# Attention scores from two float32r parts, with the matmul for a row maximum and the matmul for a score in opposite row halves of TensorE

**Profile.** The page is one execution under the profiler, slowest core; times in us unless marked ns, Lnnn a source line. Parts: engine busy times, 40 slices in busy tenths (PEclk is TensorE's granted clock), DMA queues, the critical chain, the costliest instruction groups (busy, mean ns, idle before and its releaser), DMA issues.

```text
span 1717.1 us, 24877 instructions
## 1 busy us (share of the span) xinstructions
PE 1574.2 (92%) x7476; PEld 772.8 (45%) x7476; DVE 1080.4 (63%) x1819; ACT 814.1 (47%) x1440; POOL 349.8 (20%) x247
## 2 busy tenths in 40 slices
PE   4677798988999999999999999999998999999996
PEld 2243474433674222222222222222224688888885
DVE  6744475416888888888888888888315624343433
ACT  1233230144445777677767777777860222222221
POOL 6344300021012666667600000000000000000000
PEclk8887799999999999999999999999999999999998
DMA  8000010168845444333433333321056300101010
GB/s 267 5 5 5 15 60 25 49 202 246 219 168 147 94 94 83 89 83 80 94 59 57 57 59 58 52 41 23 9 153 180 133 0 1 50 0 49 0 49 25
DMA packets 98437, 132.45 MB, mean 77 GB/s; under 512 B 10912, under 2 KB 53024, under 8 KB 98272
## 3 DMA queue, kind: packets, MB, share of 16 engines
q1 hardware_dynamic: 91256, 105.37, 25.0%
q0 software_dynamic: 6912, 25.17, 4.9%
q10 hardware_dynamic: 136, 0.28, 0.1%
HBM read 92.25 MB, written 38.54 MB: 76 GB/s over the span
## 4 chain that ended last, share of the span: by engine, by line
PE 75%; issue 8%; DVE 8%; POOL 3%; ACT 3%; DMA 2%; SPq 1%; DVEq 0%; ACTq 0%; POOLq 0%
PE psum L1449 15%; PE psum L1326 14%; PE psum L1439 12%; PE psum L1509 10%; PE psum L1522 5%; PE psum L1315 3%; PE psum L1488 2%; PE psum L1368 2%; PE psum L1357 1%; PE psum L1359 1%; PE psum L1358 1%; ACT probs L745 1%; POOL rstd L551 1%; PE psum L1231 1%; DVE mx L1002 1%
## 5 line engine op out<-in xcount | busy, mean ns | idle before, releaser
L1002 DVE TENSOR_REDUCE mx<-psum 128x1 f32<-128x512 f32 x1024 | 639.4, 683 | 141.3 <-PE psum L1326 139.4
L745 ACT ACTIVATE probs<-psum 128x512 f32<-128x512 f32 x1024 | 531.8, 603 | 195.2 <-PE psum L1439 195.2
L1326 PE MATMUL psum<-kst,qst 96*128 96x512 bf16 x1024 | 385.6, 384 | 26.5 <-DVE nml L1016 8.6
L1439 PE MATMUL psum<-qst,kst 98*128 98x512 bf16 x1024 | 383.8, 382 | 7.5 <-ACT probs L745 6.6
L1449 PE MATMUL psum<-probs,vg 128*32 128x512 f32 x2048 | 272.5, 604 | 0.1
L1326 PEld LDWEIGHTS psum<-kst,qst 96*128 96x128 bf16 x1024 | 97.6, 97 | 358.0 <-DVE mx L1002 274.5
L1509 PE MATMUL psum<-x3h,tern_sb 128*128 (+1 forms) x512 | 199.3, 389 | 0.8 <-DVE x3l L1135 0.8
L1509 PE MATMUL psum<-x3l,tern_sb 128*128 (+1 forms) x512 | 199.2, 389 | 0.0
L623 POOL TENSOR_TENSOR rstd<-varr,mhalf 128x4 f32<-128x4 f32 x8 | 8.1, 1012 | 848.4 <-DVE varr L1122 848.4
L1164 DVE SCALAR_TENSOR_TENSOR hid<-psum,pc,sg 128x512 f32<-128x512 f32 x64 | 48.0, 750 | 176.6 <-ACT sg L777 176.6
L1439 PEld LDWEIGHTS psum<-qst,kst 98*128 98x128 bf16 x1024 | 98.4, 98 | 106.5 <-ACT probs L745 45.9
(11 more groups left out here) (194 smaller groups left out, 1648.3 us busy)
## 6 DMA issues: line engine op xcount, KB each, us to landing
wabs<-tern POOLq DMA_DIRECT2D x24, 512.0 KB, 4.6
qk_dram<-parts SPq DMA_DIRECT2D x16, 768.0 KB, 3.5
qst<-qk_dram SPq DMA_DIRECT2D x96, 128.0 KB, 4.2
kst<-qk_dram SPq DMA_DIRECT2D x96, 128.0 KB, 6.7
wraw<-tern POOLq DMA_DIRECT2D x24, 512.0 KB, 3.8
v_dram<-vpad SPq DMA_DIRECT2D x16, 512.0 KB, 3.7
vg<-v_dram SPq DMA_DIRECT2D x16, 512.0 KB, 4.8
x1t<-x_feat SPq DMA_DIRECT2D x4, 1024.0 KB, 10.5
```

The costliest lines, as they stand in the source:

```text
L745: nc.scalar.activation(probs[n % (2 * GH)][:, a * HALF:a * HALF + HALF], psum[:, score_bank(c, e), :], ACT.Exp, scale=DK ** -0.5).then_inc ...
L1002: nc.vector.tensor_reduce(mx[c % 2][:, j, qt, a:a + 1], psum[:, max_bank(c, m), :], AX.X, ALU.max).then_inc(mx_read, 2)
L1326: mm(psum[:, max_bank(c, m), :], qst[c % 3][0:SR, j, P * qt:P * qt + P], kst[c % 3][0:SR, j, a * HALF:a * HALF + HALF], start=True, stop=T ...
L1439: mm(psum[:, score_bank(c, e), :], kst[c % 3][0:SR + 2, j, P * kt:P * kt + P], qst[c % 3][0:SR + 2, j, a * HALF:a * HALF + HALF], start=Tr ...
```

**Timings so far.**

| what | value |
| --- | --- |
| time, median of 3 runs (lowest to highest) | 1724.05 us (1722.95 to 1732.72) |
| the profiled execution: its own time, its span | 1718.94 us, 1717.1 us |
| busy over the span: PE, DVE, ACT, POOL | 92%, 63%, 47%, 20% |
| chain that ended last: PE, issue, DVE | 75%, 8%, 8% |
| row maxima on VectorE: busy, count | 639.4 us, 1024 |
| exponentials on ScalarE: busy, count | 531.8 us, 1024 |
| granted TensorE clock, mean | 0.964 |

**Reference program.**

```python
def proj(w):
    y = jnp.einsum('bsd,ed->bse', x, w)
    return y.reshape(B, S, HEADS, D_K).transpose(0, 2, 1, 3)
q, k, v = (proj(w_q), proj(w_k), proj(w_v))
scores = jnp.einsum('bhqd,bhkd->bhqk', q, k) / jnp.sqrt(jnp.float32(D_K))
attn = jax.nn.softmax(scores, axis=-1)
out = jnp.einsum('bhqk,bhkd->bhqd', attn, v)
```

**Modification.** The stack of one head holds two float32r parts instead of three bf16 parts, and three products instead of six: 48 rows, and 50 with the two rows of maxima. Two heads of a group lie in one stack, one in rows 0 to 49 and one in rows 64 to 113. The order of the matmuls is changed so that a `maximum` and the `scores` after it read different row halves. The third part, with one operation on ScalarE (`mid_part`) and one on VectorE (`last_part`) per projected unit, is gone. The parts and maxima that go through device memory are 4 bytes wide. GpSimd sets the whole of each key stack to one, not two rows, ahead of the first load into it. `gather` waits for the four exponentials of its half, and the output copy `copy_o` is done in two halves.

```diff
-        parts = [sb(sq_, f"parts{i}", [P, 3, L], BF16) for i in range(2)]
-        resid = [sb(sq_, f"resid{i}", [P, L]) for i in range(2)]
+        parts = [sb(sq_, f"parts{i}", [P, 2, L], F32R) for i in range(2)]
...
-            qst[i], kst[i] = sb(at, f"qst{i}", [P, GH, L], BF16), sb(at, f"kst{i}", [P, GH, L], BF16)
+            qst[i], kst[i] = sb(at, f"qst{i}", [P, GH // 2, L], F32R), sb(at, f"kst{i}", [P, GH // 2, L], F32R)
...
-        Q_PART, K_PART = (0, 0, 1, 0, 2, 1), (0, 1, 0, 2, 0, 1)
-        SR = 6 * DK
+        Q_PART, K_PART = (0, 0, 1), (0, 1, 0)
+        SR = 3 * DK
+        RT = P // 2
...
+        def maximum_of(m):
+
+            return m // 8, m // 4 % 2, m % 2, m // 2 % 2
+
+        def score_of(e):
+
+            return e // 8, e // 2 % 2, 1 - e % 2, e // 4 % 2
...
-                        nc.gpsimd.memset(kst[k][SR:SR + 2, :, :], 1.0).then_inc(ones_ready, 1)
+                        nc.gpsimd.memset(kst[k][:, :, :].bitcast(F32), 1.0).then_inc(ones_ready, 1)
...
             def maximum(i, c, m):
 
-                qt, j, a = m // (2 * GH), m // 2 % GH, m % 2
+                qt, p, r, a = maximum_of(m)
+                k = slice(RT * r, RT * r + SR)
...
-                mm(psum[:, max_bank(c, m), :], qst[c % 3][0:SR, j, P * qt:P * qt + P], kst[c % 3][0:SR, j, a * HALF:a * HALF + HALF], start=True, stop=True).then_inc(mx_done, 1)
+                mm(psum[:, max_bank(c, m), :], qst[c % 3][k, p, P * qt:P * qt + P], kst[c % 3][k, p, a * HALF:a * HALF + HALF], start=True, stop=True).then_inc(mx_done, 1)
...
-                n, a = e // 2, e % 2
-                kt, j = n // GH, n % GH
+                kt, p, r, a = score_of(e)
+                k = slice(RT * r, RT * r + SR + 2)
                 at_least(pe, exp_done, i, 192, 64 * c + e - 2)
-                mm(psum[:, score_bank(c, e), :], kst[c % 3][0:SR + 2, j, P * kt:P * kt + P], qst[c % 3][0:SR + 2, j, a * HALF:a * HALF + HALF], start=True, stop=True).then_inc(score_done, 1)
+                mm(psum[:, score_bank(c, e), :], kst[c % 3][k, p, P * kt:P * kt + P], qst[c % 3][k, p, a * HALF:a * HALF + HALF], start=True, stop=True).then_inc(score_done, 1)
...
-                at_least(pe, exp_done, i, 192, 64 * c + 2 * GH * kt + 2 * GH)
+                at_least(pe, exp_done, i, 192, 64 * c + 2 * GH * kt + GH * a + GH)
```

More of the change, by code:

```diff
@@ L172, in build @@
         nm = sb(at, "nm", [P, GH * KT])
-        nmh = sb(at, "nmh", [GH * KT, P], BF16)
-        nml = sb(at, "nml", [GH * KT, P], BF16)
+        nmh = sb(at, "nmh", [GH * KT, P], F32R)
+        nml = sb(at, "nml", [GH * KT, P], F32R)
         pst = ExitStack()
@@ L231, in build @@
         st_x2 = sem("st_x2")
-        ld_qkv, hi_ready, r1_ready, mid_ready, lo_ready, qk_done = (sem(n) for n in ("ld_qkv", "hi_ready", "r1_ready", "mid_ready", "lo_ready", "qk_done"))
+        ld_qkv, hi_ready, lo_ready, qk_done = (sem(n) for n in ("ld_qkv", "hi_ready", "lo_ready", "qk_done"))
         xh_ready, xl_ready, wh_ready, wl_ready = (sem(n) for n in ("xh_ready", "xl_ready", "wh_ready", "wl_ready"))
@@ L243, in build @@
         tern_chain = sem("tern_chain")
-        qk_dram = nc.dram_tensor("qk_dram", [2, 3, B * D, L], BF16).ap()
+        qk_dram = nc.dram_tensor("qk_dram", [2, 2, B * D, L], F32).ap()
         v_dram = nc.dram_tensor("v_dram", [NGRP, L, GH * 2 * DK], F32).ap()
-        nm_dram = nc.dram_tensor("nm_dram", [2, GH * KT, P], BF16).ap()
+        nm_dram = nc.dram_tensor("nm_dram", [2, GH * KT, P], F32).ap()
         o_dram = nc.dram_tensor("o_dram", [B * D, L], F32).ap()
@@ L356, in load_stack, with rows @@
             def load_stack(i, c, which=(0, 1)):
-                rows = lambda w, n: qk_dram[w, n].rearrange("(g j d) t -> g d j t", j=GH, d=DK)[i * 3 + c] if isinstance(i, int) else \
-                    qk_dram[w, n].rearrange("(g j d) t -> g d j t", j=GH, d=DK)[bass.ds(i * 3 + c, 1)].rearrange("o d j t -> (o d) j t")
+                def rows(w, n, r):
+                    heads = qk_dram[w, n].rearrange("(g p r d) t -> r g d p t", p=GH // 2, r=2, d=DK)[r]
+                    return heads[i * 3 + c] if isinstance(i, int) else heads[bass.ds(i * 3 + c, 1)].rearrange("o d p t -> (o d) p t")
+                if isinstance(i, int) and i * 3 + c < 3:
+                    sp.wait_ge(ones_ready, i * 3 + c + 1)
                 for st, w, order in [((qst, 0, Q_PART), (kst, 1, K_PART))[k] for k in which]:
-                    for m, n in enumerate(order):
-                        sp.dma_start(st[c % 3][DK * m:DK * m + DK, :, :], rows(w, n)).then_inc(ld_stack[c % 3], 16)
+                    for r in range(2):
+                        for m, n in enumerate(order):
+                            sp.dma_start(st[c % 3][RT * r + DK * m:RT * r + DK * m + DK, :, :].bitcast(F32), rows(w, n, r)).then_inc(ld_stack[c % 3], 16)
             def load_v(i, c):
@@ L371, in load_nm @@
                 for r, src in ((0, nmh), (1, nml)):
-                    sp.dma_start(nm_dram[r], src[:, :]).then_inc(st_nm, 16)
+                    sp.dma_start(nm_dram[r], src[:, :].bitcast(F32)).then_inc(st_nm, 16)
                 at_least(sp, st_nm, i, 3 * 32, 32 * (c + 1))
-                sp.dma_start(qst[c % 3][SR:SR + 2, :, :].rearrange("r j t -> r (j t)"), nm_dram.rearrange("r p t -> r (p t)")).then_inc(ld_nm[c % 3], 16)
+                for r in range(2):
+                    sp.dma_start(qst[c % 3][RT * r + SR:RT * r + SR + 2, :, :].bitcast(F32), nm_dram.rearrange("n (p r q) t -> r n p (q t)", p=GH // 2, r=2)[r]).then_inc(ld_nm[c % 3], 16)
             def store_parts(u):
@@ L379, in store_parts @@
                 r0 = b * D + P * c
-                sp.dma_start(qk_dram[w, :, r0:r0 + P, :].rearrange("n p t -> p n t"), parts[u % 2][:, :, :]).then_inc(st_parts[u % 2], 16)
+                sp.dma_start(qk_dram[w, :, r0:r0 + P, :].rearrange("n p t -> p n t"), parts[u % 2][:, :, :].bitcast(F32)).then_inc(st_parts[u % 2], 16)
             def store_v(t):
@@ L409, in store_o @@
             def store_o(i, c):
-                at_least(sp, o_ready, i, 3, c + 1)
+                at_least(sp, o_ready, i, 6, 2 * c + 2)
                 for j in range(GH):
@@ L599, in _ @@
                     for k in range(2):
-                        nc.gpsimd.memset(kst[k][SR:SR + 2, :, :], 1.0).then_inc(ones_ready, 1)
+                        nc.gpsimd.memset(kst[k][:, :, :].bitcast(F32), 1.0).then_inc(ones_ready, 1)
                         pool.wait_ge(ones_ready, k + 1)
             pool.wait_ge(qk_done, 2 * KC)
-            nc.gpsimd.memset(kst[2][SR:SR + 2, :, :], 1.0).then_inc(ones_ready, 1)
+            nc.gpsimd.memset(kst[2][:, :, :].bitcast(F32), 1.0).then_inc(ones_ready, 1)
             pool.wait_ge(ones_ready, 3)
@@ L695, in hi_part @@
                 nc.scalar.activation(parts[u % 2][:, 0, :], psum[:, qk_banks(u), :].rearrange("p a t -> p (a t)"), ACT.Copy).then_inc(hi_ready, 1)
-            def mid_part(u):
-                act.wait_ge(r1_ready, u + 1)
-                nc.scalar.activation(parts[u % 2][:, 1, :], resid[u % 2][:, :], ACT.Copy).then_inc(mid_ready, 1)
             def high_weights(u):
@@ L708, in _ @@
                 evac_x(NT + t, t)
-            for f, u in ((mid_part, 0), (hi_part, 1), (mid_part, 1)):
-                f(u)
+            hi_part(1)
             act.wait_ge(st_x2, 64)
@@ L732, in _ @@
                     high_weights(u + 2)
-                if u < NU - 1:
-                    mid_part(u)
                 if u < 10:
@@ L740, in group, with copy_o @@
                 for e in range(2 * GH * KT):
-                    n, a = e // 2, e % 2
+                    kt, p, r, a = score_of(e)
                     at_least(act, score_done, i, 192, 64 * c + e + 1)
                     if e % (2 * GH) == 0:
[L744 to L754, removed]
+                        at_least(act, pv_done, i, 48, 16 * c + 2 * kt - 2)
+                    nc.scalar.activation(probs[GH * (kt % 2) + 2 * p + r][:, a * HALF:a * HALF + HALF], psum[:, score_bank(c, e), :], ACT.Exp, scale=DK ** -0.5).then_inc(exp_done, 1)
+                    if e in (5, 9) and not first:
+                        copy_o(i, c - 1, e // 9)
+            def copy_o(i, c, a):
+                at_least(act, pv_done, i, 48, 16 * c + 15 + a)
+                if a == 0:
+                    at_least(act, st_o, i, 3 * 128, 128 * c)
+                nc.scalar.activation(o_sb[:, a * HALF:a * HALF + HALF], psum[:, 4 + a, :], ACT.Copy).then_inc(o_ready, 1)
             over_groups(act, group)
-            copy_o(0, NGRP - 1)
-            act.wait_ge(o_ready, NGRP)
+            for a in range(2):
+                copy_o(0, NGRP - 1, a)
+            act.wait_ge(o_ready, 2 * NGRP)
             for j in range(GH):
@@ L986, in _, with lo_part @@
                 ln_tiles(1, q, bproj_done)
-            def first_part(u):
+            def lo_part(u):
                 dve.wait_ge(hi_ready, u + 1)
[L990 to L996, removed]
```

(45 more changed lines are left out.)

**Forecast.** TensorE was taken to bound the attention stage; with pairs side by side VectorE would, freeing at most 84 us over 232 rounds, about 62 us after keeping back a quarter. Predicted 1662 us, range 1638 to 1705 us.

**After the run.** Slower: a run takes 2.1% more time than it did.

The changed kernel takes 1763.81 us in the median of 4 runs (1750.22 to 1772.89), beside 1724.22 us before (four runs, one more than in the table above): a ratio of 1.0209, with a 95% interval of 1.0163 to 1.0256. It is slower by about 2%, where a gain of 62 us was forecast.

What follows compares the result with a forecast made beforehand.

Steps and rivals of the forecast that it cites:

- a gain of 62 us: Attention stage: expected saving of about 62 us, from at most 84 us with a quarter kept back.
- The diagnosis: Attention stage: TensorE sets the pace, busy 98.41 of 100 us; eight matmuls and a gather make about 2.82 us a round.
- The pairs: Attention stage: two matmuls in different row halves run together, a pair costing 0.23 to 0.37 us, TensorE's round 2.0 to 2.6.
- VectorE's 2.48 us becomes the limit: Attention stage: with TensorE's round at 2.0 to 2.6 us, VectorE's four maxima, 2.48 us a round, set the pace.
- VectorE's idle 0.36 us per round: Attention stage: VectorE's idle time before its four maxima, taken as waiting for TensorE, 0.36 us a round.
- a quarter of its 84 us: Attention stage: of at most 232 x 0.36 = 84 us, the share kept by reductions between groups and rounds still starving VectorE.
- The rival: Attention stage: pairs do not overlap, 1,856 matmuls each cost 0.01 us more, about 1743 us; slower by over 1%: chance 0.08.
- The chances of 0.86 and 0.08: Whole kernel: chance 0.86 of faster by over 1%, 0.08 of slower by over 1%.
- a few us that wider stores might take back: Wider stores, set against the gain: a loss of possibly a few us.

**Why the prediction was wrong.**

**The diagnosis was half right.** It said that TensorE sets the pace of the attention stage, from 98.41 busy us of 100 and a sum of eight matmuls and a gather for one round. This held. With each gather of the kernel before cut into two halves of its columns, TensorE had a quarter of a microsecond more to do in a round, the round became a quarter of a microsecond longer (3.09 us for 2.85), and the kernel took 1.0292 of the time before.

**The pairs ran side by side, as forecast.** Matmuls of different row halves start at the same time, and TensorE's busy share fell from 98.41 to 86.26 us of 100. The Trainium skill, in "TensorE: Matmul & The Clock Gate", Part 3, says that matmuls on separate tiles of the array run concurrently, and draws their starts about 4 ns apart; the trace agrees, with two starts in the same hundredth of a microsecond (802.61 us).

**The step that failed was "VectorE's 2.48 us becomes the limit".** It took VectorE's idle 0.36 us per round as time spent waiting for a slow TensorE, and added up engines as if each could run at its own rate once the slowest was relieved. A second limit of nearly the same length stood behind: the ring through the three PSUM banks that hold maxima. The fourth maximum of a round waits until VectorE has read the first; behind that maximum come the rest of its pair and the whole gather of 0.99 us, in program order; only then can the next round's first maximum run. Before, TensorE's work in a round was 2.85 us and the ring about 2.77, so at most 0.08 of the 0.36 us could be won by relieving TensorE alone. The change then made the ring 2.85 us long: a lone maximum of float32r takes 0.50 us where the bf16 one took 0.39, and its reduction starts 0.60 us behind it (802.61 to 803.21) where it was 0.49 (801.42 to 801.91). So removing TensorE's work left the round at 2.85 us, and VectorE's idle time in it at 0.37. The forecast had kept back a quarter of its 84 us for rounds in which TensorE's order still starves VectorE; those rounds kept nearly the whole. At full clock a group went from 47.0 to 46.5 us, about 7 us over the stage's 14.5 groups (14.5 x 0.5) instead of 62. This is the main cause of the missing gain, and it is shown: with the gather of the changed kernel cut into two halves of 256 columns, one after the second pair and one after the fourth, and nothing else changed, the kernel took 1669.12 us, 0.9665 of the time before, a group took 40.7 us and VectorE was busy 98.73 us of 100. That is the gain that had been forecast, and the forecast's price for the stage (62 us, at most 84) was sound once the ring was open: the stage went from 688.2 us before to 623.7. Against the changed kernel the profiled execution is 114.6 us shorter, 70.7 of them in the stage and 33.3 in the last one and a half groups, where the clock stayed up.

**What made it slower was not in the sum.** Two losses stood against 7 us of gain, and the start of the program varied by about as much from one execution to the next. In the last one and a half groups, where no maxima are left and scores stand alone, the granted clock fell to 1.2 GHz and stayed there: 87.1 us instead of 58.4. With one more matmul in the other row half ahead of each of those scores the clock stayed at 2.4 GHz, the stretch took 62.9 us, and the kernel came to 1742.18 us, 1.0076 of the time before instead of 1.0209. Among the projections, where a maximum has no partner either, the stretch took 151.5 us for 141.7, and it took 151.5 to 151.9 us in all the other runs with float32r parts and 141.7 in both other runs with bf16 parts; a lone float32r matmul of half the rows takes 0.50 us from its weight load to its end where the bf16 one took 0.39, and each wait for a bank ends that much later. That cause is read from the traces and was not isolated from the wider stores of the same stretch. In the attention stage the clock also fell for a while behind each stall of 2.4 to 2.7 us at the end of a pass of the loop over groups; stalls of 2.3 to 2.9 us stand at the same place before, with the clock at 1.0; why it fell in one and not in the other is not shown. As the traces read, these falls, and one at the start of the stage, took back the 7 us and 6 more.

**The rival was the wrong one.** The forecast's way to the other side was that pairs would not overlap (1743 us). They overlap, and the kernel is slower all the same. The chances of 0.86 and 0.08 rested on one question, whether halves run together, and left out what else is as long as the limit that is removed. The forecast also counted nothing for the projections, but for a few us that wider stores might take back. They became 9.8 us longer, and the longer lone matmul, to which the traces point, was in no term of the sum.

**What stays open.** What the pairs add by themselves was not measured. With each score put in the same row half as the maximum ahead of it, two maxima ran side by side and then two scores, so the matmuls still overlapped. The nearest comparison is between the two kernels with the cut gather, 40.7 us a group with pairs and float32r, 50.1 us without pairs and in bf16.

Nor is it settled what brings the clock down among the last scores. In the changed kernel with its gather cut in two the same scores had no pauses of 0.45 us before them, and the clock stayed up. With the last scores of the kernel before contracted over 50 rows it stayed up in the profiled execution (1717.73 us), but four of ten executions took 1739.48 to 1748.89 us, and where they lost their clock is not on record.

**What to carry to other kernels.**

An engine at 98% with another idle 13% does not mean that the second one's idle time is yours once the first is relieved: follow a PSUM bank round its ring (written, read, freed, what stands in program order ahead of the next write) and add up that ring as well. If it is as long as the busy engine's work, shorten both, here by cutting the one long block between two writes. And when work is taken from TensorE, look for the stretches where its matmuls are left alone, and check the granted clock there.

**What the runs showed of the hardware.**

- The granted clock differed between executions of one kernel. The changed kernel ran at mean clocks of 0.929 to 0.943 in four executions, 1772.89 to 1750.22 us, in that order. The clock lost is enough for the spread: 0.014 of some 1760 us is 25 us, an estimate, and the spread is 22.7. With each score in the row half of the maximum ahead of it, and the whole gather, mean clocks of 0.872 down to 0.806 were seen, with 1887.83 to 1992.84 us.
- TensorE's busy share as the profile prints it did not tell where the clock would fall. In that slowest kernel TensorE was busy 95% in the stretches at 2.4 GHz, and stretches at 1.2 GHz lasted 100 us and more; in the attention stage of the changed kernel it was busy 86%, and a fall lasted some 17 us (740 to 757 us). The Trainium skill, in "TensorE: Matmul & The Clock Gate", Part 1, describes a kernel whose TensorE pauses briefly between groups of matmuls while it goes round PSUM banks, and whose clock goes to and fro between the two levels. The changed kernel's 0.45 us pauses among its last scores, with the fall behind them, agree with it as far as the fall; there the clock did not come back before the last score. The kernel before with 0.26 us pauses stayed at 2.4 GHz, and so did the changed kernel with its gather cut in two, which had the same scores and hardly a pause.
- A float32r weight load of 48 or 50 rows took 0.19 us where the bf16 one of 96 or 98 rows took 0.10. A lone matmul took 0.50 us from the start of its load to its end, where the bf16 one took 0.39; behind other matmuls it took 0.40.
- Matmuls of different row halves did not keep the program's order of starting: with the order maximum, score (same half), maximum, score (other half), both maxima had started by 804.15 us and the scores were first seen at 804.48 us. That TensorE works in the program's order, as the opening says, holds in these records only within one row half.
- In the kernel before, each half of a gather cut by columns cost 0.57 us, where the whole one took 0.99, and the first maximum behind each half 0.32 us, where others took 0.22.
